# Second weight's magnitude sums on ScalarE, a coarser first ternary quarter, and second products four blocks behind the first

**Profiler page.** The page is one execution under the profiler, slowest core; times in us unless marked ns, Lnnn a source line. Parts: engine busy times, 40 slices in busy tenths (PEclk is TensorE's granted clock), DMA queues, the critical chain, the costliest instruction groups (busy, mean ns, idle before and its releaser), DMA issues.

```text
span 1047.9 us, 16829 instructions
## 1 busy us (share of the span) xinstructions
PE 1020.6 (97%) x5178; PEld 483.5 (46%) x5178; DVE 792.2 (76%) x1423; ACT 749.4 (72%) x1637; POOL 432.5 (41%) x1114
## 2 busy tenths in 40 slices
PE   3999999999999999999999999999999999999998
PEld 1444444445454455544544544444444444444443
DVE  7989788787868678888688786688776767766645
ACT  6876777796868656687587685565877767766875
POOL 0538556363638336444173133244422334333310
PEclk9999999999999999999999999999999999999999
DMA  9576868689667748666557587577567767756764
GB/s 360 111 137 116 176 121 170 85 164 164 128 118 129 153 97 148 107 113 117 95 110 123 91 160 122 112 161 122 120 138 126 140 132 131 146 105 110 140 128 111
DMA packets 436777, 139.80 MB, mean 133 GB/s; under 512 B 425936, under 2 KB 425936, under 8 KB 436176
## 3 DMA queue, kind: packets, MB, share of 16 engines
q1 hardware_dynamic: 430560, 123.00, 62.1%
q0 software_dynamic: 4576, 15.73, 5.7%
q10 hardware_dynamic: 1552, 0.01, 0.1%
HBM read 25.17 MB, written 8.39 MB: 32 GB/s over the span
## 4 chain that ended last, share of the span: by engine, by line
PE 81%; DVE 7%; POOL 3%; issue 3%; DMA 3%; ACT 2%; SPq 1%; DVEq 0%; POOLq 0%; ACTq 0%
PE A L644 35%; PE H L593 17%; PE HY L593 8%; PE S L688 7%; PE HG L593 4%; PE S L662 3%; PE H L585 2%; DMA Gacc<-WT 2%; PE SQ L662 1%; PE SQ L759 1%; DVE scratch L1304 1%; DVE scratch L1143 1%; ACT xT L975 1%; DVE X L1151 1%; DVE stA L1049 1%
## 5 line engine op out<-in xcount | busy, mean ns | idle before, releaser
L644 PE MATMUL A<-wp,scratch 128*128 128x512 fp8e4 x1984 | 468.1, 379 | 1.1 <-DVE X L1151 0.7
L644 PEld LDWEIGHTS A<-wp,scratch 128*128 128x128 f16 x1984 | 193.8, 98 | 236.3 <-issue 2.2
L1143 DVE SCALAR_TENSOR_TENSOR scratch<-scratch,kap 128x512 f16<-128x512 f32 x256 | 191.3, 748 | 102.9 <-ACT scratch L895 101.7
L593 PE MATMUL H<-wf,xT 128*128 128x512 fp8e4 x960 | 227.3, 379 | 2.1 <-DMA xT<-scratch 0.9
L895 ACT ACTIVATE scratch<-scratch,kap 128x512 f16<-128x512 f32 x256 | 185.2, 723 | 8.3
L902 ACT ACTIVATE scratch<-scratch 128x512 fp8e4<-128x512 f32 x256 | 157.9, 617 | 0.0
L593 PEld LDWEIGHTS H<-wf,xT 128*128 128x128 f16 x960 | 92.7, 98 | 111.8 <-DVE HG L1131 3.3
L593 PE MATMUL HY<-wf,xT 128*128 128x512 fp8e4 x480 | 123.2, 379 | 0.0
L479 POOL TENSOR_TENSOR g_half<-g_tot 128x8 f32<-128x8 f32 x31 | 9.6, 309 | 270.7 <-ACT scratch L902 270.7
L887 ACT ACTIVATE scratch<-scratch,hscale 128x512 f32<-128x512 f32 x60 | 43.4, 723 | 106.0 <-DVE scratch L1137 105.9
L887 ACT ACTIVATE scratch<-HY,hscale 128x512 f32<-128x512 f32 x60 | 41.0, 684 | 78.8 <-PE HY L593 78.7
(11 more groups left out here) (270 smaller groups left out, 1489.2 us busy)
## 6 DMA issues: line engine op xcount, KB each, us to landing
out<-X SPq DMA_DIRECT2D x32, 256.0 KB, 2.4
X<-x POOLq DMA_DIRECT2D x14, 512.0 KB, 5.1
X<-wfT SPq DMA_DIRECT2D x4, 1024.0 KB, 9.8
scratch<-scratch SPq DMA_TRANSPOSE x256, 3.2
qT<-WT POOLq DMA_DIRECT2D x12, 256.0 KB, 4.1
Gacc<-WT POOLq DMA_DIRECT2D x12, 256.0 KB, 3.9
X<-wpT SPq DMA_DIRECT2D x2, 1024.0 KB, 15.9
scratch<-wpT SPq DMA_DIRECT2D x2, 1024.0 KB, 20.2
```

What stands on the lines that cost most here:

```text
L593: last = nc.tensor.matmul(dst[:], xT_block(G // 2, rows, h, c), wf[:, G % 2, block, c, :], start=start and c == 0 and h == 0, stop=False, ...
L644: last = nc.tensor.matmul(A_of(u)[:], GT[:, Q % T_RING, 4 * h + f, :], wp[:, 4 * j + f, :], start=(first and f == 0 and h == 0), stop=(las ...
L1143: V.scalar_tensor_tensor(g[:, D:2 * D], gf[:, Q % G_RING, :], kap[:, 0:1], g[:, 0:D], ALU.mult, ALU.subtract).then_inc(lo_done, 1)
```

**Starting point.**

| | before |
|---|---|
| median of 3 runs | 1048.21 us (1047.89 to 1048.36) |
| profiled execution, its own time | 1049.75 us |
| span of the profile | 1047.9 us |
| TensorE (PE) busy | 1020.6 us, 97% |
| VectorE (DVE) busy | 792.2 us, 76% |
| ScalarE (ACT) busy | 749.4 us, 72% |
| GpSimd (POOL) busy | 432.5 us, 41% |
| granted TensorE clock, whole span | 1.0 |

**Computes.**

```python
def ternarize_weights(w):
    gamma = jnp.mean(jnp.abs(w))                      # over the whole weight
    return jnp.sign(jnp.round(w / (gamma + EPS))) * gamma

def bitlinear(x, w):
    xn = layer_norm(x)
    x_hat = xn + jax.lax.stop_gradient(absmax_quant(xn) - xn)      # value: the quantized row
    w_hat = w + jax.lax.stop_gradient(ternarize_weights(w) - w)    # value: the ternary weight
    return jnp.einsum('bsd,od->bso', x_hat, w_hat)

def ffn(x, w_fc, w_proj):                             # w_fc 2048x512, w_proj 512x2048
    h = jax.nn.gelu(bitlinear(x, w_fc), approximate=False)
    return bitlinear(h, w_proj)

x = x + 0.5 * ffn(layernorm(x), w_fc, w_proj)         # x: 2 x 2048 x 512, float32
x = x + attn(layernorm(x), W, b)
x = x + 0.5 * ffn(layernorm(x), w_fc, w_proj)
```

**Patch.** ScalarE sums the magnitudes of all four parts of the second weight before its first step; the sums of part 2 on VectorE and of part 3 behind step 0 are gone. VectorE makes the first quarter of the first weight ternary in two pieces of 128x1024 instead of four of 128x512, and the semaphore counts follow. The matmul that adds up the second weight's sums moves from step 4 to step 2. In tile 0 the second product of a block stands four steps behind its first product instead of five; tile 1 has no second product in steps 0 and 1, where before only step 0 had none.

```diff
--- before.py
+++ after.py
@@ -59,7 +59,7 @@
     TOK = SUB * P
     NT = NB * T // TOK
     TPB = T // TOK
-    LAG = 6
+    LAG, LAG_0 = 6, 4
     DELAY = 3
     STEPS = 16
     G_RING, P_RING, T_RING = 3, 4, 5
@@ -492,7 +492,7 @@
 
             def load_WT(c):
                 if c == 0:
-                    pool.wait_ge(tern_f, 7)
+                    pool.wait_ge(tern_f, 5)
                 pool.dma_start(WT_st[:, c, :], WT_v[:, c, :]).then_inc(s_WT[c // 2], 16)
 
             def ln_pow_F(k):
@@ -580,7 +580,7 @@
                 wait(pe, gelu_done, s - 1)
                 pe.wait_ge(x0_saved, i + 1)
                 for c in range(DC):
-                    pe.wait_ge(tern_f, c + 1 if j == 0 else DC + j)
+                    pe.wait_ge(tern_f, c // 2 + 1 if j == 0 else 2 + j)
                     for h in range(2):
                         last = nc.tensor.matmul(H[s % 2][:], xT0[:, DC * h + c, i * P:(i + 1) * P],
                                                 wf_quarter(j)[:, c // 2, c % 2, :],
@@ -695,11 +695,11 @@
                         hooks(s)
                     if n == 0:
                         fc0(s)
-                        if s >= LAG - 1:
-                            proj(0, s - LAG + 1)
+                        if s >= LAG_0:
+                            proj(0, s - LAG_0)
                     else:
                         fc(STEPS * (n - 1) + s)
-                        if n > 1 or s > 0:
+                        if n > 1 or s >= LAG - LAG_0:
                             proj(*divmod(STEPS * n + s - LAG, STEPS))
                     if with_q and s in Q_AT:
                         q_product(n, Q_AT.index(s))
@@ -802,12 +802,11 @@
             turn_x0(3)
 
             def first(b):
-                if b == 4:
-                    pe.wait_ge(abs_act, 5)
-                    pe.wait_ge(abs_dve, 4)
+                if b == 2:
+                    pe.wait_ge(abs_act, 6)
                     nc.tensor.matmul(A[0][:, 0:4], ones32[:], absum[:, 1, 0:4], start=True, stop=True
                                      ).then_inc(total_ready, 1)
-                if b == 6:
+                if b == LAG_0:
                     pe.wait_ge(scal, 6)
                 if b == 15:
                     pe.wait_ge(tern_p, 4)
@@ -978,7 +977,7 @@
             def sign(k):
 
                 if k > 0:
-                    act.wait_ge((tern_f, tern_p)[k - 1], (DC + 3, 3)[k - 1])
+                    act.wait_ge((tern_f, tern_p)[k - 1], (5, 3)[k - 1])
                 else:
                     act.wait_ge(thr_p, 3)
                 j = min(k, 1)
@@ -1005,13 +1004,11 @@
                 nc.scalar.activation(xT0[:, :, i * P:(i + 1) * P],
                                      X0[i][:].bitcast(F16).rearrange("p (k t) -> p k t", k=2 * DC), ACT.Copy
                                      ).then_inc(x0_saved, 1)
-            for c in range(2):
+            for c in range(4):
                 abs_sum_p(c)
             act.wait_ge(scal, 5)
 
             def first(b):
-                if b == 0:
-                    abs_sum_p(3)
                 if b in (6, 8, 10):
                     sign((6, 8, 10).index(b))
 
@@ -1535,8 +1532,8 @@
             V.tensor_scalar(theta[:, 0, 1:2], gam[:, 0:1], -0.5 * MEAN, -0.5 * EPS_BIT, ALU.mult, ALU.add
                             ).then_inc(thr_f, 1)
             dve.wait_ge(thr_f, 2)
-            for c in range(DC):
-                ternary(0, wf_st[:, c, 0:D], wf_quarter(0)[:, c // 2, c % 2, :], low16[:, 0, :], tern_f)
+            for h in range(2):
+                ternary(0, wf_st[:, 2 * h:2 * h + 2, 0:D], wf_quarter(0)[:, h], low16[:, 0:2, :], tern_f)
 
 
             V.tensor_scalar(hscale[:], gam[:, 0:1], MEAN / XF, None, ALU.mult).then_inc(scal, 1)
@@ -1544,12 +1541,6 @@
             dve.wait_ge(scal, 3)
             V.reciprocal(kap[:], kinv[:]).then_inc(scal, 1)
             V.tensor_scalar(cs[:], gam[:, 0:1], 0.5 * MEAN / 64, None, ALU.mult).then_inc(scal, 1)
-            def abs_sum_p(c):
-                dve.wait_ge(s_wp[c], 16)
-                V.tensor_reduce(absum[:, 1, c:c + 1], wp_st[1][:, 4 * (c - 2):4 * (c - 2) + 4, :], AX.XY, ALU.add,
-                                apply_absolute_value=True).then_inc(abs_dve, 1)
-
-            abs_sum_p(2)
             ternary_f(D, D)
             dve.wait_ge(scal, 5)
```

**After the run.** Change in run time: +0.55%.

The changed kernel takes 1054.49 us (median of 6 runs, 1052.77 to 1057.19) against 1048.7 us for the kernel before (6 runs, 1047.89 to 1049.6). The ratio is 1.0055, 95% interval 1.0043 to 1.0067, so it is slower by 4.5 to 7.0 us.

What follows compares the result with a forecast made beforehand. TensorE was taken to bound the kernel, nearly gapless from 37.19 us into tile 1. Terms 1.7 + 1.7 + 1.5 - 0.5 = 4.4 us slower gave a forecast of 1052.4 us, range 1049.9 to 1054.3.

Steps and rivals of the forecast that it cites:

- the start of the second products is set by VectorE's rounding of the second weight: Head of tile 0: VectorE's rounding ends near 38.9 us, so second products start 1.7 us later than at 37.19.
- the second GELU: ScalarE, head of tile 0: its second GELU block moves from 30.07 to about 32.4 us, behind all four magnitude sums.
- one block less of the first product is done by then: Tile 0, when second products start: TensorE has done five first-product blocks, not six, leaving another 1.73 us of work.
- a wait opens at the head of tile 1: Tile 1, step 1: without its second-product block, ScalarE's saving and copying is uncovered; TensorE stands still about 1.5 us.
- 0.5 us come back from a later wait on VectorE: After the uncovered copy in tile 1: a later wait of 0.57 us may go away, counted as 0.5 us off.

**Why the direction was right and the size just too small.**

**The main cause of the measured outcome** is the shorter distance of tile 0, four steps instead of five; the later rounding of the second weight comes second. With the distance alone changed on the kernel before, the kernel took 1053.76 us against 1048.89, ratio 1.0036, and the head of tile 1 was 3.49 us late, against 4.88 for the whole change. With the distance put back in the changed kernel it took 1051.41 us and was 2.46 us late there, although TensorE's clock fell in that profile; with one of ScalarE's sums put back behind block 0 as well, which left the clock up, it was 1.48 us late. Over all eight profiles the lateness is the shift of the second products' start, plus two blocks of eight matmuls (2 x 1.73 us) when the distance is four, plus nothing when it is five, within 0.05 us.

**That the start of the second products is set by VectorE's rounding of the second weight, behind the low half of block 1: right.** I gave 1.7 us and it was 1.43 (37.19 to 38.62); the second GELU came at 32.16 and not at 32.4. Putting the rounding behind block 0 instead ended it 1.8 us sooner and moved the start to 37.97.

**That one block less of the first product is done by then, 1.73 us: right.** TensorE has a wait of 1.67 us there, where it had 0.33 before.

**That a wait opens at the head of tile 1: right in place and nearly in size, wrong in cause.** I laid it to ScalarE's copy into HY, which nothing covered any more, and gave 1.5 us. The waits were 1.36 us on that copy and 0.27 us on VectorE's seed of HG, 1.63 together. With block 11's second product put back to cover the copy, that wait was gone and one of 1.68 us on the seed took its place. What rules there is the way from block 15, tile 0's last block of the first product, through its GELU and low half, and then VectorE's own list (the copy of Tsum, the next rows and their sums, two blocks of the weight, a low half, statistics) to the seed of HG; VectorE is busy for 8.63 of the 8.77 us from block 15's low half to the end of that seed. From that block to the product that needs the seed it was 12.31 to 12.33 us in all eight profiles. Before, TensorE had work for nearly just that long. The second product of block 10, moved ahead of block 15, delays that block by 1.73 us and leaves TensorE waiting for nearly as long behind it. That the 1.5 us came so near is in part luck: the sum of the two waits is fixed by the way to the seed, and the copy only takes the first share of it.

**That 0.5 us come back from a later wait on VectorE: wrong, the step that failed.** The wait of 0.57 us at 99.48 us in the kernel before stood unchanged at 104.36 in the changed one, since VectorE's list moves with block 15 as a whole. So nothing came back. Without that step the sum is 1.7 + 1.7 + 1.5 = 4.9 us, and the head of tile 1 was 4.88 us late.

**The range, up to 1054.3, was too low by 0.2 us.** From the forecast of 1052.4 to the measured 1054.49 it is 2.1 us: 0.5 is the step above; 0.2 is that the forecast stood below its own sum (1048.21 + 4.4 = 1052.6); 0.5 is that the kernel before took 1048.7 us in six runs and not 1048.21; and 0.9 is what the median moved beyond the head of tile 1. The median moved by 5.8 us, in a second measurement of the same two kernels by 5.4, and both intervals (4.5 to 7.0 and 2.4 to 6.5 us) hold the 4.88 us of the head. So it is not shown that the 0.9 us is there at all. A loss that grows steadily through the later tiles is not seen: from the head of tile 1 to the last matmuls of the first product, some 950 us later, the lateness changed by between -2.0 and +0.3 us in the seven profiles, measured against one profile of the kernel before that was itself an execution about 1 us above its median (1049.75 us). The waits of the later tiles change between executions: at one transposition near 224 us TensorE waited 0.94 us before the change and 1.39 and 2.34 us in two profiles after it, and near 676 to 693 us the profile of before has waits of 0.51, 0.61, 0.51 and 0.23 us that the first profile of the change has not. I had allowed 1.9 us above the forecast for all of that.

**TensorE's clock** was in no term of the forecast. With all sums ahead of the first GELU TensorE pauses for 1.8 to 3.3 us before block 2, and in four of the five profiles with that pause the granted clock then read 0.50 (1.2 GHz), for three to four microseconds in three of them and nearly seven in one. What it cost depends on what else the start of the second products waited for. In the changed kernel the shorter fall cost 0.1 us, as the rounding was later still: the start was 38.62 without the fall and 38.73 with it. With block 11's second product put back in tile 1 the fall was the long one, and the start came at 39.07, 0.47 us after the rounding. With five steps it cost about 1 us, 39.67 with the fall against 38.69 in the variant with a shorter pause and no fall, which differs in where one sum stands too. By a formula of the Trainium skill, "TensorE: Matmul & The Clock Gate", section "Back-to-back issue gap", about N / 1.2 ns from one matmul to the next on the slow clock, an estimate for 512 columns is 427 ns; the trace agrees, with weight loads, one for each matmul, 0.42 to 0.43 us apart where 0.50 was granted.

**What to carry to other kernels.**

Before shortening the distance between two products that share TensorE, find the block that starts another engine's long list for the next stage. Whatever is put ahead of that block delays the whole list, and whatever is taken from behind it turns into waiting. Here that block came 2 x 1.73 us later against the start of the second products: one block of the first product was still undone at that start, and one block of second products had moved ahead of it. When two waits stand one after the other ahead of the same product (1.36 on the copy, 0.27 on the seed), covering the first tells which one rules. And work taken from one engine is no gain if it goes in front of what that engine itself waits for: ScalarE took over VectorE's sum of 2.28 us ahead of its first GELU, and VectorE, which has to wait for that GELU, then stood idle for 4.02 us until 31.75 us.

**What the runs showed of the hardware.**

- The granted clock seems to be recorded too high for a stretch. In the first profile of the change it reads 1.00 from 20 to 26 us, and yet weight loads of the first blocks start 0.43 us apart, the pace that goes with 0.50 elsewhere; in its second profile, with the same pace, it reads 0.70 from 20 to 24 and 0.74 from 24 to 26. The Trainium skill, "TensorE: Matmul & The Clock Gate", section "Seeing it yourself", warns that clock events in a trace have been seen to be unreliable, and these two profiles bear it out. So the pace of the rows is the better witness.
- A pause alone did not decide the fall of the clock: a pause of 2.82 us ahead of the sums' matmul left it at 1.00 in one profile of the changed kernel (eight weight loads behind it took 1.41 us), one of 3.27 us was followed by 0.50 in the next profile of the same kernel, and so was one of 1.77 us in the variant with the rounding put behind block 0.
- Coarser pieces saved VectorE time in rounding: a quarter of the first weight took two times 0.75 + 1.28 us in pieces of 128x1024, where four pieces of 128x512 took 0.49 + 0.75 us each, 4.06 against 4.96 us.
